# Attention maxima taken from the projected tile, with k copied block by block

## The edit

The maxima multiply k1 (its rows of q, and the first row of k against the row of ones) by k2, as soon as a block of 512 columns of k2 has been copied; the first row of k is copied to `shift` and added back there. k's low part goes over q in k1 only when the maxima of a block of queries have been taken. The copies go per block. Projections are one per step (steps 0 to 3 instead of two each in 0 and 1), the maxima are spread evenly over steps 3 to 28 (three in each step from 5 before), three banks take turns, GpSimd splits the weights of the next head at step 8 (VectorE at step 31 before), and VectorE forms the low half in steps 29 and 31 instead of 2 and 29. Before the first head, TensorE also waits for both tiles' ones.

```diff
-MAX_FROM = 5
+MAX_FROM = 3
+MAX_TO = 28
+MAXES = 64
+SPLIT_AT = 8
-LOW_DVE = (2, 29)
+LOW_DVE = (29, 31)
+AUX_BANKS = (5, 6, 7)
...
-    if v < 2:
-        jobs += [("proj", parity, 2 * v), ("proj", parity, 2 * v + 1)]
-    if MAX_FROM <= v < SHIFT_AT:
-
-        n = sum(SIDE - len(aux_jobs(p - v + u + PAIR, True)) for u in range(MAX_FROM, v))
-        jobs = [("max", parity, k) for k in range(n, min(64, n + SIDE - len(jobs)))] + jobs
+    if v < 4:
+        jobs.append(("proj", parity, v))
     if v == SHIFT_AT:
         jobs.append(("shift", parity))
     return jobs
 
 
+def maxes_in(v):
+
+    n = 0
+    for u in range(MAX_FROM, v + 1):
+        due = -(-MAXES * (u - MAX_FROM + 1) // (MAX_TO - MAX_FROM + 1))
+        n = min(due, MAXES, n + SIDE - max(len(head_jobs(u + i * HEAD, False)) for i in range(2)))
+    return n
...
 def max_operands(n):
 
-    return (n // 2, n % 2) if n < 16 else (8 + (n - 16) // 2, n % 2) if n < 32 else ((n - 32) // 2, 2 + n % 2)
+
+    four, m = divmod(n, 16)
+    t, kb = (m % 4, m // 4) if four == 0 else (m // 4, m % 4)
+    return 4 * four + t, kb
...
-            def spread(i, n, half):
-
-                cols = slice(half * T // 2, (half + 1) * T // 2)
-                sp.wait_ge(kq_split, n * 2 + half + 1)
-                sp.dma_start(f32(q1[i][0:DH, cols]), f32(k1[i][DH:P, cols])).then_inc(spread_hi, 16)
-                sp.dma_start(f32(q1[i][DH:P, cols]), f32(k1[i][DH:P, cols])).then_inc(spread_hi, 16)
-                sp.dma_start(f32(k2[i][DH:P, cols]), f32(k1[i][0:DH, cols])).then_inc(spread_hi, 16)
-                sp.wait_ge(spread_hi, n * 96 + half * 48 + 48)
-                sp.dma_start(f32(k1[i][DH:P, cols]), f32(q2[i][0:DH, cols])).then_inc(spread_lo[half], 16)
+            def spread(i, n):
+
+                for b in range(NB):
+                    cols = slice(b * BLK, (b + 1) * BLK)
+                    sp.wait_ge(kq_split, n * NB + b + 1)
+                    sp.dma_start(f32(k2[i][DH:P, cols]), f32(k1[i][0:DH, cols])).then_inc(k2_in[b], 16)
+                    if b % 2:
+                        if b == NB - 1 and (not isinstance(n, int) or n):
+                            sp.wait_ge(shift_in, n * 16)
+                        cols = slice((b - 1) * BLK, (b + 1) * BLK)
+                        sp.dma_start(f32(q1[i][0:DH, cols]), f32(k1[i][DH:P, cols])).then_inc(q1_in, 16)
+                        sp.dma_start(f32(q1[i][DH:P, cols]), f32(k1[i][DH:P, cols])).then_inc(q1_in, 16)
+                sp.wait_ge(q1_in, n * 64 + 64)
+                sp.dma_start(f32(shift[:]), f32(k1[i][0:1, :]).rearrange("o (t n) -> o t n", t=NT)).then_inc(k_row_in, 16)
+
+            def spread_lo(i, n, max_done):
+
+                for b in range(NB):
+                    cols = slice(b * BLK, (b + 1) * BLK)
+                    sp.wait_ge(aux_done, max_done(b))
+                    sp.dma_start(f32(k1[i][DH:P, cols]), f32(q2[i][0:DH, cols])).then_inc(k_lo_in, 16)
 
             def place_shift(i, n):
                 sp.wait_ge(shift_ready, n + 1)
-                for half in range(2):
-                    sp.wait_ge(spread_lo[half], n * 16 + 16)
+                sp.wait_ge(k_lo_in, n * 64 + 64)
                 sp.dma_start(f32(q2[i][0:1, :]).rearrange("o (t n) -> o t n", t=NT), f32(shift[:])).then_inc(shift_in, 16)
...
-                    return pe.matmul(out, q1[i][:, t * P:(t + 1) * P], k1[i][:, cols(kb)], start=True, stop=True)
+                    return pe.matmul(out, k1[i][:, t * P:(t + 1) * P], k2[i][:, cols(kb)], start=True, stop=True)
...
             pe.wait_ge(normed, 3 * NB)
+            pe.wait_ge(ones_done, 2)
             pe.wait_ge(wkq_ready, 1)
...
-                    for half in range(2):
-                        if job[0] == "max" and job[2] == 16 * half:
-                            pe.wait_ge(spread_lo[half], (n + 1) * 16 + 16)
+                    if job[0] == "max" and new_block(job[2]) is not None:
+                        pe.wait_ge(k2_in[new_block(job[2])], (n + 1) * 16 + 16)
...
-                    nc.vector.tensor_copy(shift[:], src[0:NT, 0:P]).then_inc(aux_used, 1)
+                    dve.wait_ge(k_row_in, 16 if isinstance(n, int) and n < 0 else n * 16 + 32)
+                    nc.vector.tensor_tensor(shift[:], src[0:NT, 0:P], f32(shift[:]), ALU.add).then_inc(aux_used, 1)
...
+            def split_wkq(g, p):
+                nc.gpsimd.tensor_copy(wkq_hi[:], wkq[:]).then_inc(wkq_half, 1)
+                pool.wait_ge(wkq_half, g * 2 + p // HEAD + 1)
+                nc.gpsimd.tensor_tensor(wkq_lo[:], wkq[:], f32(wkq_hi[:]), ALU.subtract).then_inc(wkq_ready, 1)
```

More of the change, by code:

```diff
@@ L49, with head_jobs @@
 ROT = 6
-MAX_FROM = 5
+MAX_FROM = 3
+MAX_TO = 28
+MAXES = 64
 SIDE = 3
 SHIFT_AT = 29
+SPLIT_AT = 8
 H_RING = 5
 DOWN_BANK = (0, 1, 0, 3)
-LOW_DVE = (2, 29)
-def aux_jobs(p, last):
+LOW_DVE = (29, 31)
+AUX_BANKS = (5, 6, 7)
+def head_jobs(p, last):
     v, parity = p % HEAD, (p // HEAD + 1) % 2
@@ L82, in aux_jobs @@
     return jobs
+def maxes_in(v):
[4 more added lines that the diff above has]
+    return n
+def aux_jobs(p, last):
+    v, parity = p % HEAD, (p // HEAD + 1) % 2
+    jobs = head_jobs(p, last)
+    if last and p >= HEAD:
+        return jobs
+    return [("max", parity, n) for n in range(maxes_in(v - 1), maxes_in(v))] + jobs
 def max_operands(n):
-    return (n // 2, n % 2) if n < 16 else (8 + (n - 16) // 2, n % 2) if n < 32 else ((n - 32) // 2, 2 + n % 2)
+    four, m = divmod(n, 16)
+    t, kb = (m % 4, m // 4) if four == 0 else (m // 4, m % 4)
+    return 4 * four + t, kb
 def low_on_dve(p, last):
@@ L115, in block_program, with first_bank @@
         o_ps = ps[:, 4, 0:4 * (DH + 1)].rearrange("p (t v) -> p t v", v=DH + 1)
-        def aux_bank(m, first=False):
-            return 4 + m % 4 if first else 6 + m % 2
+        def first_bank(m):
+            return 4 + m % 4
         xT = sb("xT_sb", [P, T])
@@ L236, in block_program @@
         w_in = [sem(f"w_in{i}") for i in range(2)]
-        wkq_ready = sem("wkq_ready")
+        wkq_ready, wkq_half = sem("wkq_ready"), sem("wkq_half")
         v_in = [sem(f"v_in{i}") for i in range(2)]
@@ L240, in block_program @@
         kq_split = sem("kq_split")
-        spread_hi = sem("spread_hi")
-        spread_lo = [sem(f"spread_lo{i}") for i in range(2)]
+        k2_in = [sem(f"k2_in{b}") for b in range(NB)]
+        q1_in, k_row_in, k_lo_in = sem("q1_in"), sem("k_row_in"), sem("k_lo_in")
         shift_ready, shift_in = sem("shift_ready"), sem("shift_in")
@@ L256, in first_jobs, with tick_jobs @@
             return [j for j in aux_jobs(p, False) if j[0] in ("proj", "max", "shift")]
+        def tick_jobs(p, last, first):
+            return first_jobs(p) if first else aux_jobs(p, last)
         PROLOGUE = [j for p in range(ROT) for j in first_jobs(p)]
-        AUX_FIRST = NB + 4 * NT + 1
-        assert AUX_PAIR % 2 == 0
+        AUX_FIRST = NB + MAXES + 1
         def aux_before(p, last, first=False):
@@ L266, in aux_before, with aux_bank, banks_to, used_before @@
             return AUX_FIRST + len(PROLOGUE) + sum(len(aux_jobs(q, last)) for q in range(ROT, p))
+        def aux_bank(p, k, last, first=False):
+            n = sum(len(tick_jobs(q, last, first)) for q in range(0 if first else ROT, p)) + k
+            return AUX_BANKS[n % 3]
+        def banks_to(p, k, last, first):
+            return [aux_bank(q, j, last, first) for q in range(0 if first else ROT, p + 1)
+                    for j in range(len(tick_jobs(q, last, first)) if q < p else k)]
+        def used_before(p, k, last, first):
+            def back(banks):
+                return (banks[::-1] + [bank]).index(bank)
+            bank, banks = aux_bank(p, k, last, first), banks_to(p, k, last, first)
+            if first:
+                return back(banks)
+            return min(back(before + banks) for before in (banks_to(ROT, 0, False, True),
+                                                           banks_to(ROT + PAIR, 0, False, False)))
+        def turn_back(p, k, last):
+            earlier = aux_jobs(p - 1, last) + aux_jobs(p, last)[:k]
+            return earlier[::-1].index(("turn", aux_jobs(p, last)[k][1]))
         def low_count(p, last, dve):
@@ L326, in _ @@
             load_w(1, 1)
-            for half in range(2):
-                spread(0, 0, half)
+            spread(0, 0)
+            spread_lo(0, 0, lambda b: NB + 16 * b + 16)
             place_shift(0, 0)
@@ L334, in _, with max_done @@
             load_wo(0)
-            for half in range(2):
-                spread(1, 1, half)
+            spread(1, 1)
             def pair_moves(g, last):
+                def max_done(v0, b):
+                    p = next(p for p in range(v0 + ROT, v0 + HEAD) if maxes_in(p % HEAD) >= 16 * b + 16)
+                    before = aux_before(p, last) + 16 * b + 16 - maxes_in(p % HEAD - 1)
+                    return g * AUX_PAIR + before
                 if not last:
                     load_w(0, g * 2 + 2)
```

(49 more changed lines are left out.)

## The computation

```python
x = x + attn_a(layernorm(x))        # linear attention
x = x + ffn(layernorm(x))           # silu(gate) * up, then down
x = x + attn_b(layernorm(x))        # softmax attention, below
x = x + ffn(layernorm(x))

# attn_b
Q, K, V = split(x @ W.T + b, 3)     # 16 heads of 64
dots = einsum("hik,hjk->hij", q, k) * 64 ** -0.5
out  = softmax(dots) @ v            # heads joined, then @ out_w.T + out_b
```

## Baseline

| what | value |
|---|---|
| median of 3 runs | 1544.01 us (1538.46 to 1550.08) |
| the profiled execution | 1554.92 us, span 1553.1 us |
| granted TensorE clock, mean | 0.968 |
| busy: TensorE, its weight loads | 1450.2 us (93%), 1103.6 us (71%) |
| busy: VectorE, ScalarE, GpSimd | 1069.5 us (69%), 1084.8 us (70%), 1126.7 us (73%) |
| maxima: TensorE x1024, VectorE x1024 | 443.3 us, 698.8 us |

### Profiler output for the unedited kernel

The page is one execution under the profiler, slowest core; times in us unless marked ns, Lnnn a source line. Parts: engine busy times, 40 slices in busy tenths (PEclk is TensorE's granted clock), DMA queues, the critical chain, the costliest instruction groups (busy, mean ns, idle before and its releaser), DMA issues.

```text
span 1553.1 us, 41947 instructions
## 1 busy us (share of the span) xinstructions
PE 1450.2 (93%) x16346; PEld 1103.6 (71%) x16346; DVE 1069.5 (69%) x1587; ACT 1084.8 (70%) x1196; POOL 1126.7 (73%) x561
## 2 busy tenths in 40 slices
PE   6798889998999999998999899999999999999988
PEld 2454567777777777777778777777777777777755
DVE  6756968685858676776768585868587777776333
ACT  1244577876777768676867677777778687778964
POOL 2335578786878778786878687868787687878765
PEclk9899999999999999999999999999999999999999
DMA  3001030202020201102020202020201102020000
GB/s 92 1 1 35 22 86 2 71 2 74 2 71 2 54 21 32 42 9 67 2 71 2 74 2 71 2 74 2 54 19 34 41 10 63 2 71 17 2 1 27
DMA packets 25197, 51.61 MB, mean 33 GB/s; under 512 B 6832, under 2 KB 13232, under 8 KB 25008
## 3 DMA queue, kind: packets, MB, share of 16 engines
q1 hardware_dynamic: 22640, 47.56, 11.9%
q10 hardware_dynamic: 2368, 1.32, 0.3%
HBM read 5.67 MB, written 1.05 MB: 4 GB/s over the span
## 4 chain that ended last, share of the span: by engine, by line
PE 73%; DVE 9%; DMA 8%; issue 5%; POOL 3%; SPq 1%; ACT 1%; DVEq 0%; ACTq 0%; POOLq 0%
PE ps L501 17%; PE ps L515 13%; PE ps L516 12%; PE ps L528 7%; PE ps L530 6%; PE ps L532 6%; DMA k<-k 4%; DMA k<-q 3%; POOL p_lo L1050 3%; DVE maxes L912 3%; PE ps L508 2%; PE ps L402 2%; DVE k L901 2%; PE ps L404 1%; PE ps L403 1%
## 5 line engine op out<-in xcount | busy, mean ns | idle before, releaser
L1050 POOL TENSOR_TENSOR p_lo<-p,p_hi 128x1024 f16<-128x1024 f32 x472 | 1008.6, 2143 | 284.3 <-ACT p_hi L723 283.0
L912 DVE TENSOR_REDUCE maxes<-ps 128x1 f32<-128x512 f32 x1024 | 698.8, 690 | 194.8 <-PE ps L501 192.3
L719 ACT ACTIVATE p<-ps 128x1024 f32<-128x1024 f32 x512 | 530.0, 1035 | 305.4 <-PE ps L516 301.5
L723 ACT ACTIVATE p_hi<-ps 128x1024 f16<-128x1024 f32 x512 | 527.5, 1030 | 0.0
L501 PE MATMUL ps<-k,q 128*128 128x512 f32 x1024 | 443.3, 437 | 51.6 <-DMA k<-q 26.6
L528 PEld LDWEIGHTS ps<-v_head,p_hi 128*128 128x128 f16 x4096 | 376.7, 97 | 135.1 <-issue 114.0
L528 PE MATMUL ps<-v_head,p_hi 128*128 128x65 f16 x4096 | 438.6, 195 | 9.4 <-DVE o_sb L953 6.9
L530 PE MATMUL ps<-v_head,p_hi 128*128 128x64 f16 x4096 | 435.0, 196 | 0.0
L532 PE MATMUL ps<-v_head,p_lo 128*128 128x65 f16 x4096 | 432.4, 193 | 0.0
L515 PE MATMUL ps<-q,k 128*128 128x512 f32 x1024 | 427.4, 417 | 2.3 <-ACT p L708 1.9
L516 PE MATMUL ps<-q,k 128*128 128x512 f32 x1024 | 410.3, 401 | 0.0
(11 more groups left out here) (128 smaller groups left out, 946.9 us busy)
## 6 DMA issues: line engine op xcount, KB each, us to landing
q<-k SPq DMA_DIRECT2D x64, 256.0 KB, 3.8
v_head<-v_all SPq DMA_DIRECT2D x16, 516.0 KB, 3.5
k<-k SPq DMA_DIRECT2D x32, 256.0 KB, 4.3
k<-q SPq DMA_DIRECT2D x32, 256.0 KB, 3.0
xT_sb<-in_xT SPq DMA_DIRECT2D x4, 256.0 KB, 6.9
wkq<-in_wkq SPq DMA_DIRECT2D x16, 64.0 KB, 2.3
out_xT<-xT_sb SPq DMA_DIRECT2D x4, 256.0 KB, 2.1
v_all<-in_wgu SPq DMA_DIRECT2D x2, 384.0 KB, 5.7
```

What stands on the lines that cost most here:

```text
L719: nc.scalar.activation(p32[:, p % RING, :], src, ACT.Exp, scale=DH ** -0.5)
L723: nc.scalar.activation(p_hi[:, p % RING, :], src, ACT.Exp, scale=DH ** -0.5).then_inc(hi_done, 1)
L912: ins = nc.vector.tensor_reduce(maxes[:, t, kb:kb + 1], src, AX, ALU.max).then_inc(aux_used, 1)
L1050: nc.gpsimd.tensor_tensor(p_lo[:, p % RING, :], p32[:, p % RING, :], p_hi[:, p % RING, :], ALU.subtract).then_inc(lo_pool, 1)
```

## Forecast, written ahead of the run

TensorE was taken to bound the kernel in the sixteen heads. About 6 us a head, some 90 us in fifteen, less what comes back, was counted as 4 us a head: 1544 - 60 = 1484 us, range 1464 to 1514.

## On the chip

New time over old: 0.992, so faster.

The changed kernel takes 1531.0 us, the median of 13 runs (1527.92 to 1540.16), against 1544.01 us before (13 runs, 1534.97 to 1550.94). The ratio is 0.992, with a 95% interval of 0.9897 to 0.9942: faster by 0.8%, some 13 us where 60 were forecast. The profiled execution took 1529.1 us, with a mean granted clock of 0.981 (0.968 before).

What follows compares the result with a forecast made beforehand.

Steps and rivals of the forecast that it cites:

- 2.74 and 3.4: At a head's start in the old kernel: TensorE idle 2.74 us and 3.4 us lost at lower granted clocks.
- one short copy in place of two rounds of copies: Before a head's first maximum: one 512-column transfer replaces three transfers and a fourth, so wait and clock loss go.
- unchanged work of TensorE: In the sixteen heads: TensorE keeps the same number of matmuls of the same shapes.
- the late shift: At a head's end: later shift, perhaps 0.5 to 1 us with k's low part; missing the next head, about 1560 us.
- This term of the sum: At the starts of fifteen heads: idle time and clock loss, about 6 us a head, some 90 us together.
- three steps after its projection: At a head's start: the 512-column transfer lands about then, when the first maximum is due, so no wait.
- the longer wait for GpSimd's ones: Before the first projections: TensorE waits for GpSimd's ones about as much as the shorter transfer saves.

## Review

### Why the prediction was right in kind and wrong in size

**The main cause.** Before, the first maximum of a head waited for copies that ran one after the other. The change removes that wait: 22.5 us over 14 heads before, nothing after. Two runs show that the time hangs on it. With the old kernel's maxima begun one step later and nothing else changed it takes 1523.92 us instead of 1541.73. With a wait of 2.9 us put back into the changed kernel it takes 1570.86 instead of 1532.46. The gain stayed small for two reasons. There was less to save: 1.6 us of this wait a head and 1.0 us of clock loss behind it, where the forecast had 2.74 and 3.4. And the change made a new wait of 0.8 us a head, because one of VectorE's low halves now stands among the projections; with it one step earlier the kernel takes 1518.92 us instead of 1532.46.

How much of the gain is the clock is less certain. TensorE's clock can fall behind such a wait: with the wait put back it is at 0.50 there again in 8 of 14 heads. The Trainium skill, page "TensorE: Matmul & The Clock Gate", section "What's actually happening", puts it that the throttled clock is the resting state and that activity lifts it; this agrees with the 0.50 seen behind idle time, which is the level of 1.2 GHz. In the two profiled executions the clock loss between 250 and 1400 us goes from 30.7 to 1.7 us. But over the runs in which both kernels stood side by side the mean granted clock was 0.975 before and 0.979 after, which makes about 6 us of clock loss in a whole execution, as an estimate.

**What was right.** The forecast said that one short copy in place of two rounds of copies would free the first maximum, at unchanged work of TensorE, and that the late shift would not hold up the next head. Both hold: no wait for a copy is left among TensorE's waits between 250 and 1400 us, and the transposition of the maxima waits for 1.6 us in seven heads together.

**First error: one head's start taken for all fifteen.** This term of the sum was the most mis-sized. The forecast counted 6 us lost per head and 90 us in all, from a single start with 2.74 us idle and 3.4 us of clock loss. In the same trace that is the second longest wait for the copies of fourteen: seven last 1.5 to 3.0 us and seven 0.7 to 0.9, together 22.5 us, 1.6 us a head. The clock loss behind these waits is 13.7 us. So the copies cost 36.2 us in 14 heads, 2.6 us each, or some 39 us in fifteen. The profiled execution was also longer than every one of the 13 runs, 1554.92 us against 1550.94 for the longest and a median of 1544.01. The old kernel's runs follow their clock: 1535.03 us at 0.981 and 1548.79 us at 0.970, with 0.968 in the profiled one. A clock loss that is read from one execution carries that scatter.

**Second error: a wait that the change does not touch.** At six of the fourteen heads' starts about 3 us of idle time were not the copies. The profile calls them "issue", which is time in which the engine waited for nothing that the profile shows: 19.1 us before and 18.0 after. They stand between the last job of step 5 and the first of step 6, in both kernels, and that is where the program's loop over pairs of heads turns; that the turn itself is their cause is read from the place and was not tried. The clock can fall behind this wait too. It did so at all six places before, for 17.0 of the 30.7 us of clock loss; at one and three of the six in two traces of the changed kernel; at four with VectorE's low half a step earlier; and at all six, for 13.6 us, in the old kernel with its maxima a step later. So these 17.0 us cannot be put down to the copies. That only 1.7 us of them are left in the changed kernel's first trace may be chance; no run settles it.

**Third error: VectorE's queue was left out.** The forecast let the first maximum come three steps after its projection and saw no wait at the head's start. But the change also moved one of VectorE's low halves to step 31, which VectorE does between the first two projections. It takes 2.93 us there, VectorE's reads of the later projections are late, and TensorE waits 0.8 us for them in each head, a term that the forecast put at nothing. With that low half one step earlier and nothing else changed, the kernel takes 1518.92 us instead of 1532.46. So the change holds about 23 us against the old 1541.73, and this one constant gave 13.5 of them back.

**The sum.** Of the 60 us forecast, about 23 us were to be had by this change, and 9 to 13 us came. The new order's other parts (the copies per block, three banks, the even spread) were not run one by one; with the low half moved, all of them together stand at 1518.92 us, and the one-step delay in the old kernel at 1523.92 us, with intervals that overlap.

**Left open.** The forecast set the longer wait for GpSimd's ones before the first projections against the shorter copies. The first head's shift is taken at 200.4 and 201.9 us in two traces with the old order and at 203.2 and 201.8 us in two traces of the changed kernel, so no gain from this part shows; it was not tried apart.

### What to carry to other kernels

Before a stall seen once is multiplied by the number of its places, add up that wait over the whole stretch, and separate it from a neighbour that looks alike but has another releaser. When a first consumer comes too early for its transfer, try to begin it a step later before the transfer is rebuilt: here that was one constant, and it brought more than the rebuild as it stood. Before a gain is put down to the clock, compare the granted clock over all runs, and not only that of two profiled ones. After moving work on an engine with spare time, look at what stands behind it in that engine's order, and at what the other engines do in the same moment.

### What the runs showed of the hardware

The same low half on VectorE took 1.23 us when GpSimd was between two of its own, and 2.93 us when it began 0.29 us after one of GpSimd's, which lasted until 689.35 us; the GpSimd one that came next took 2.84 us instead of 2.14. The Trainium skill, page "SBUF — State Buffer", section "Who interferes with whom", says that "A DVE instruction with two SBUF inputs contends with a GpSimd instruction that reads SBUF"; the low half has two such inputs on both engines, and these times agree.

The clock does not fall behind every wait of the same length. In the changed kernel's first trace it stays at 1.00 through five of the six "issue" waits, as here through one of 3.05 us (by stretch):

```profile
700.00:705.00 5.00, 1.95 (x28) 1.23 (x28) 1.12 (x2) 1.94 (x2) 3.32 (x2) 1.00 0.47 131
705.00:710.00 5.00, 5.00 (x64) 4.02 (x63) 4.15 (x6) 3.08 (x4) 1.50 (x1) 1.00 0.27 68
```

With VectorE's low half one step earlier, the wait at the same place, 3.29 us, is followed by a fall:

```profile
695.00:700.00 5.00, 2.62 (x31) 1.75 (x29) 2.17 (x4) 2.15 (x3) 3.97 (x2) 0.97 0.50 106
700.00:705.00 5.00, 4.08 (x24) 3.08 (x25) 2.08 (x3) 1.04 (x2) 0.28 (x1) 0.50 0.44 137
705.00:710.00 5.00, 5.00 (x50) 4.01 (x47) 3.17 (x5) 2.83 (x3) 2.35 (x2) 0.84 0.02 3
```

What decides between the two was not found.
